# Maximum tiles of 512 keys in an attention block, with the last 64 keys of eight query tiles in one tile

## The edit

Maximum tiles are cut at every 512 keys and no longer at every 448: six whole tiles for each of the 14 query tiles. The 64 keys left over (3136 - 6x512) are computed for eight query tiles side by side in one bank, and for the other six in a second one; each of those matmuls has 64 columns. One reduction then takes eight (or six) groups of 64. That makes 84 + 2 = 86 tiles a unit. The spread over the chunks follows from their number. In the stretch before the first image a tile is placed in the block whose keys complete it.

```diff
-MAXES = QTILES * NBLK
+KBLK = 512
+WHOLE = TOK // KBLK
+REST = TOK - WHOLE * KBLK
+PACK = KBLK // REST
+MAXES = QTILES * WHOLE + -(-QTILES // PACK)
...
 def max_step(m):
 
-    return m % QTILES, m // QTILES
+    if m < QTILES * WHOLE:
+        return range(m % QTILES, m % QTILES + 1), m // QTILES
+    first = (m - QTILES * WHOLE) * PACK
+    return range(first, min(first + PACK, QTILES)), WHOLE
+
+
+def max_keys(m):
+
+    j = max_step(m)[1]
+    return min((j + 1) * KBLK, TOK)
...
-            tiles = [(0, j, q) for q in range(QTILES)]
+            tiles = [(0, m) for m in range(MAXES) if (max_keys(m) - 1) // BLK == j]
...
-        block_max = sb("block_max", [P, 2, QTILES, NBLK])
+        block_max = sb("block_max", [P, 2, QTILES, WHOLE + 1])
...
-            def max_tile(k, q, j, bank):
+            def max_tile(k, m, bank):
 
                 g = k % AUNITS // NBLK
-                for at in range(0, P, QT):
-                    t = q * P + at
-                    ins = mm(PS[at:at + QT, bank, 0:BLK], QP[0:ROWS, Q_SLOTS[k % AUNITS], t:t + QT],
-                             KP[0:ROWS, g, t // BLK, j * BLK:(j + 1) * BLK], start=True, stop=True,
-                             tile_position=(0, at))
+                queries, j = max_step(m)
+                keys = slice(j * KBLK, max_keys(m))
+                width = keys.stop - keys.start
+                for n, q in enumerate(queries):
+                    for at in range(0, P, QT):
+                        t = q * P + at
+                        ins = mm(PS[at:at + QT, bank, n * width:(n + 1) * width],
+                                 QP[0:ROWS, Q_SLOTS[k % AUNITS], t:t + QT], KP[0:ROWS, g, t // BLK, keys],
+                                 start=True, stop=True, tile_position=(0, at))
                 ins.then_inc(max_scores, 1)
...
+            def reduce_tile(k, m, bank):
+                queries, j = max_step(m)
+                width = max_keys(m) - j * KBLK
+                tile = PS[:, bank, 0:len(queries) * width].rearrange("p (q t) -> p q t", t=width)
+                V.tensor_reduce(block_max[:, k % 2, queries.start:queries.stop, j], tile, AX.X,
+                                ALU.max).then_inc(max_read, 1)
...
-                q, j = max_step(m)
-                V.tensor_reduce(block_max[:, k % 2, q, j:j + 1], PS[:, bank, 0:BLK], AX.X, ALU.max).then_inc(max_read, 1)
+                reduce_tile(k, m, MAX_BANK + (k % AUNITS * MAXES + m) % MAX_BANKS)
```

More of the change, by code:

```diff
@@ L260, in front_alone @@
             self.fix(u + 1, 1, "store_v2", j)
-            tiles = [(0, j, q) for q in range(QTILES)]
+            tiles = [(0, m) for m in range(MAXES) if (max_keys(m) - 1) // BLK == j]
             if j in (2, 3):
                 first = (j - 2) * FIRST_STEPS // 2
[L264 to L267, removed]
+                tiles += [(1, m) for m in range(first, first + FIRST_STEPS // 2)]
+            for n, tile in enumerate(tiles):
+                self.place(t + 16 + (4 * period - 4) * n // len(tiles), "first_max", tile)
         self.fix(t + 15, 1, "load_v", 0)
@@ L975, in first_max @@
                 def first_max(i, bank):
-                    k, j, q = i
-                    pe.wait_ge(keys_in[0], 96 * (j + 1))
+                    k, m = i
+                    pe.wait_ge(keys_in[0], 96 * ((max_keys(m) - 1) // BLK + 1))
                     pe.wait_ge(queries_of_unit, 96 * (k + 1))
-                    max_tile(k, q, j, bank)
+                    max_tile(k, m, bank)
                 def gn_mean(bank):
@@ L1174, in score_for_max @@
                 wait(pe, max_read, of(b, 0, AUNITS * MAXES, k * MAXES + m - lag))
-                max_tile(k, *max_step(m), max_bank(k, m))
+                max_tile(k, m, max_bank(k, m))
             do = side(0, 0)
@@ L1506, in first_max @@
                 def first_max(i, bank):
-                    k, j, q = i
+                    k, m = i
                     dve.wait_ge(max_scores, alone.maxima.index(i) + 1)
-                    V.tensor_reduce(block_max[:, k, q, j:j + 1], PS[:, bank, 0:BLK], AX.X, ALU.max).then_inc(max_read, 1)
+                    reduce_tile(k, m, bank)
                 def stats_of(j):
@@ L1691, in take_max @@
                 dve.wait_ge(max_scores, of(b, 0, AUNITS * MAXES, k * MAXES + m + 1))
-                bank = MAX_BANK + (k % AUNITS * MAXES + m) % MAX_BANKS
-                q, j = max_step(m)
-                V.tensor_reduce(block_max[:, k % 2, q, j:j + 1], PS[:, bank, 0:BLK], AX.X, ALU.max).then_inc(max_read, 1)
+                reduce_tile(k, m, MAX_BANK + (k % AUNITS * MAXES + m) % MAX_BANKS)
             def row_maxima(b, k):
```

## The computation

```python
x = x + neighbourhood_attention(group_norm(x))     # 7x7 windows, 16 heads; x is 8 x 128 x 56 x 56
t = tokens(x)                                      # 8 images, 3136 tokens, 128 channels
# the part that the change touches: 8 heads of 16 channels over all 3136 tokens
q, k, v = heads(n @ Wq + bq), heads(n @ Wk + bk), heads(n @ Wv + bv)      # n = layer_norm(t)
weights = softmax(einsum('bhqd,bhkd->bhqk', q, k) / 4)
t = t + merge(einsum('bhqk,bhkd->bhqd', weights, v)) @ Wo + bo
t = t + (layer_norm(t) @ dequantised.T) @ W.T
```

## Where the time went without the edit

| what | value |
|---|---|
| time, median of 3 runs | 9302.65 us (9293.14 to 9307.9) |
| span of the profiled execution | 9305.0 us |
| TensorE matmuls busy | 8705.1 us, 94% |
| TensorE weight loads busy | 4692.7 us, 50% |
| VectorE busy | 7484.8 us, 80% |
| ScalarE busy | 6697.0 us, 72% |
| GpSimd busy | 2837.7 us, 30% |
| busy from 4000 to 5000 us: TensorE, VectorE, ScalarE | 951.20, 809.26, 738.09 us |
| chain of work that ended last, by engine | TensorE 87%, issue 5%, VectorE 3%, ScalarE 2% |

### Profiler output for the unedited kernel

The page is one execution under the profiler, slowest core; times in us unless marked ns, Lnnn a source line. Parts: engine busy times, 40 slices in busy tenths (PEclk is TensorE's granted clock), DMA queues, the critical chain, the costliest instruction groups (busy, mean ns, idle before and its releaser), DMA issues.

```text
span 9305.0 us, 435888 instructions
## 1 busy us (share of the span) xinstructions
PE 8705.1 (94%) x173512; PEld 4692.7 (50%) x173512; DVE 7484.8 (80%) x13786; ACT 6697.0 (72%) x14241; POOL 2837.7 (30%) x2805
## 2 busy tenths in 40 slices
PE   5799999999999999999999999999999999999998
PEld 4445554555545555455554555545555455554543
DVE  6588888888787787888778877888778878789985
ACT  2377777777777777777777777777777777777777
POOL 5524441244303343034330343303432134320000
PEclk8899999999999999999999999999999999999999
DMA  1110101101011010110002000020011200011000
GB/s 44 45 43 20 28 25 41 26 21 27 24 43 26 18 28 24 48 25 20 23 25 55 16 21 24 25 52 17 22 27 27 49 14 25 25 27 30 8 11 8
DMA packets 312360, 257.48 MB, mean 28 GB/s; under 512 B 97244, under 2 KB 303052, under 8 KB 308300
## 3 DMA queue, kind: packets, MB, share of 16 engines
q1 hardware_dynamic: 310348, 229.05, 10.1%
HBM read 136.82 MB, written 78.05 MB: 23 GB/s over the span
## 4 chain that ended last, share of the span: by engine, by line
PE 87%; issue 5%; DVE 3%; ACT 2%; POOL 2%; DMA 1%; SPq 0%; ACTq 0%; DVEq 0%; POOLq 0%
PE PS L1156 23%; PE PS L1224 23%; PE PS L1209 22%; PE PS L966 6%; PE PS L1024 5%; PE PS L1032 4%; PE PS L1042 3%; ACT PB L1440 1%; DVE block_max L1694 1%; PE PS L1016 1%; PE PS L1072 1%; PE PS L998 0%; DVE X L1618 0%; DMA vT_padded<-SC 0%; DVE NM L1565 0%
## 5 line engine op out<-in xcount | busy, mean ns | idle before, releaser
L1694 DVE TENSOR_REDUCE block_max<-PS 128x1 f32<-128x448 f32 x10862 | 6160.8, 617 | 1098.6 <-PE PS L1156 1023.1
L1440 ACT ACTIVATE PB<-PS 128x448 f32<-128x448 f32 (+1 forms) x11200 | 5429.7, 545 | 1678.0 <-PE PS L1209 1645.8
L1209 PE MATMUL PS<-QP,KP 99*32 99x448 bf16 x43904 | 4261.6, 355 | 99.5 <-ACT PB L1440 50.3
L1156 PE MATMUL PS<-KP,QP 96*32 96x448 bf16 x43904 | 4230.6, 357 | 110.5 <-issue 63.3
L1224 PE MATMUL PS<-PB,VA 128*32 128x448 f32 x22400 | 2698.9, 543 | 1.6 <-issue 1.0
L1156 PEld LDWEIGHTS PS<-KP,QP 96*32 96x32 bf16 x43904 | 1389.2, 96 | 1627.2 <-DVE block_max L1694 747.3
L1209 PEld LDWEIGHTS PS<-QP,KP 99*32 99x32 bf16 x43904 | 1402.1, 97 | 1275.1 <-issue 500.4
L872 POOL TENSOR_TENSOR SC<-SC,NM 128x1120 f32<-128x1120 f32 x210 | 433.1, 2062 | 1793.9 <-DVE NM L1565 1793.9
L1224 PEld LDWEIGHTS PS<-PB,VA 128*32 128x32 f32 x22400 | 775.8, 111 | 300.8 <-issue 11.0
L846 POOL TENSOR_TENSOR QB<-Qn,C 128x896 f32<-128x896 f32 x392 | 662.1, 1710 | 11.6 <-ACT Qn L1298 11.6
L1024 PE MATMUL PS<-KR,QB 128*32 128x80 f32 x21952 | 537.6, 235 | 71.5 <-issue 23.1
(11 more groups left out here) (115 smaller groups left out, 4648.7 us busy)
## 6 DMA issues: line engine op xcount, KB each, us to landing
QP<-q_dram SPq DMA_DIRECT2D x672, 56.0 KB, 2.1
VP<-vT_padded SPq DMA_DIRECT2D x448, 70.0 KB
k_dram<-k_parts SPq DMA_DIRECT2D x56, 336.0 KB, 2.8
KP<-k_dram SPq DMA_DIRECT2D x336, 56.0 KB, 2.0
q_dram<-q_parts SPq DMA_DIRECT2D x56, 336.0 KB, 3.6
KP<-k_dram SPq DMA_DIRECT2D x48, 392.0 KB, 6.0
VA<-v_dram SPq DMA_DIRECT2D x16, 816.0 KB, 4.4
vT_padded<-SC SPq DMA_DIRECT2D x112, 112.0 KB
```

What stands on the lines that cost most here:

```text
L1156: ins = mm(PS[at:at + QT, bank, 0:BLK], QP[0:ROWS, Q_SLOTS[k % AUNITS], t:t + QT], KP[0:ROWS, g, t // BLK, j * BLK:(j + 1) * BLK], start=T ...
L1209: ins = mm(PS[k0:k0 + 32, bank, 0:BLK], KP[0:ROWSM, k // NBLK, h, c * P + k0:c * P + k0 + 32], QP[0:ROWSM, Q_SLOTS[k], h * BLK:(h + 1) * B ...
L1440: S.activation(exp_buffer(k, c)[0:n, h, :], PS[0:n, at % ST_BANKS, 0:BLK], ACT.Exp, scale=float(ADIM) ** -0.5).then_inc(exp_done, 1)
L1694: V.tensor_reduce(block_max[:, k % 2, q, j:j + 1], PS[:, bank, 0:BLK], AX.X, ALU.max).then_inc(max_read, 1)
```

## Timing with the edit

About level: a run takes 0.32% less time than it did.

The changed kernel took 9277.05 us (median of 9 runs, 9269.04 to 9294.23). The kernel before, timed beside it on the same chip, took 9307.9 us (median of 9). The ratio is 0.9968 with a 95% interval of 0.9956 to 0.998: faster by 0.3%. The profiled execution of the changed kernel was the longest of its nine, 9294.23 us with a span of 9292.4 us, so the two profiles are only 13 us apart. Two of the 17 executions of the kernel before that were timed beside the moved kernels (further down) took 13070.3 and 27358.9 us, at granted clocks of 0.62 and 0.52, and stand in no comparison.

A forecast was written before the change was run, and what follows sets the result against it. The prediction took TensorE to bound the kernel where the change acts. From 9303 us it took 23 us, 13 from waits for VectorE and 10 from fewer tiles, to reach 9280 us, between 9235 and 9325 us in 8 cases of 10.

The forecast's parts named there:

- TensorE's matmuls and columns stay, so its streaming stays.: Maximum tiles on TensorE: 43904 columns and 392 matmuls a unit before and after, so streaming time was to stay.
- The pace is 0.37 us per tile of 448.: Maximum tiles following score tiles mid-run: four matmuls of 448 columns take 0.37 us, 0.83 ns per column of a tile.
- A 512 reduction takes 683 ns.: VectorE's maximum reductions: 1.03 ns per element plus a fixed part of about 156 ns gives 683 ns for 512.
- VectorE loses 210 us of work.: VectorE over 112 units: fixed parts of 12 reductions a unit fall away, 210 us, nearly all off the path.
- The 2.5% of load: VectorE's load was to fall by 2.5%, while each reduction gets longer and chunks have three or four of them.
- A tenth of all waits of matmuls for VectorE, 130 us, comes back: 13 us.: TensorE's waits for VectorE, about 130 us over the run: a tenth was expected back, a gain of 13 us.
- 12 fewer tiles a unit give 10 us, since a tile costs 0.385 us against a pace of 0.37.: TensorE's maximum tiles: half of a 15 ns excess hangs on each tile, so 1344 fewer tiles give 10 us.
- The short matmuls carry no price; at worst 92 us.: 64-column matmuls on TensorE: 13.3 ns each, unpriced; at worst 14.6 ns more for each of 6272, 92 us, ending at 9372.
- The sum, 9280 us.: Whole kernel: 9303 - 23 = 9280 us; chance 0.45 for faster by over 0.2%, 0.37 within, 0.18 slower.

## Review

### Why the prediction gave the right number on wrong steps

The measured outcome was 0.3% faster, 9277.05 against 9307.9 us. TensorE gets its instructions in blocks of 256, pauses where the next block is not there yet, and behind many pauses its clock stands at half. **The main cause of the outcome is the granted clock: the changed kernel spent less time at the half level. How much time TensorE loses there and in pauses depends more on where its instructions stand against the blocks of 256 than on the tiles.** The mean clock was 0.98222 against 0.97967. That is worth 24 us of a difference of 23 us between the means, with time x clock the same (9115 and 9114 us). The place was tested by itself: with 64 idle instructions ahead of all work the kernel before took 9251.7 us and the changed one 9379.1 us; with 128 they took 9241.7 and 9295.3 us. The sign of the change turned over both times, so the gain is not one that the tiles bring along. In the kernel before 45 of 60 pauses of 1.5 us or more lie at one remainder of 256 instructions between two jumps, or at the jump, and after the move they lie at the same remainders and so at other matmuls.

Two limits belong to this. That the clock of just this pair differs because of the place is inferred from those moves. In the profiles of the pair the pauses for instructions are no shorter (118 us before, 129 us after); the time at the half level behind them fell by 17 us, and by 27 us behind a wait for VectorE once an image, which is no pause for instructions. And the place is not all: with VectorE's reductions cut to 430 and to 224 columns and TensorE's instructions as they were, the mean clock was 0.9777 and 0.9820, against 0.9797.

- *TensorE's matmuls and columns stay, so its streaming stays.* Right: 18.82 us a unit before and 18.86 us after.
- *The pace is 0.37 us per tile of 448.* Wrong by a factor of two. The row came from just behind a pause of 3.7 us (5004.3 to 5008.0 us), where the clock stood at its half level. At the full clock it is 0.192 us. That pause was the one at the loop's jump back. The prediction did not look at the clock of that stretch, nor ask why TensorE had paused, and so passed over what decided.
- *A 512 reduction takes 683 ns.* Right, 684 ns. *VectorE loses 210 us of work.* Mis-sized: 99.6 us. The time of one instruction includes an overlap with the next (617 ns long, 567 ns of busy time), so a fixed part taken from lengths is too long. (The 2.5% of load that the prediction named would be 2.8% by its own 210 us; it was 1.3%.)
- *A tenth of all waits of matmuls for VectorE, 130 us, comes back: 13 us.* Wrong in direction: the whole was 159 us before and 192 us after. Only the maximum tiles' own part fell: their matmuls waited 35.9 us for the reductions before and 8.5 us after, their weight loads 747 and 520 us. Most of the matmuls' part moved to the short value matmuls, which meet the stall once an image in the changed kernel (32.6 us against 4.4). Nor was VectorE's load the cause of the gain. With twice the relief (190 us) given to the kernel before, the time stayed (ratio 1.0007). With 12 short reductions a unit added to the changed kernel, which put VectorE's load back (7466.0 us), the waits stayed at 535 us and the time rose by 8 us of 31 (9285.5 us; ratio 0.9984, against 0.9968 without them, with intervals that overlap). Halving all reductions, 2123 us of work, gave 121 us. At that rate the change's relief is worth about 6 us, an estimate.
- *12 fewer tiles a unit give 10 us, since a tile costs 0.385 us against a pace of 0.37.* Wrong: that busy time counts neighbouring tiles twice, as their matmuls overlap. The starts leave no such cost: 219 - 192 = 27 ns for 64 more columns, and 64 columns at 2.4 GHz are 26.7 ns. What the tiles do give is 0.45 to 0.48 us on a unit without side work (60.05 to 59.57 us, unmoved), and 7 us on the whole last image, at all three places. In the starts of one such unit, a stall of 0.5 us ahead of a maximum tile, in the chunk of a side task of VectorE, is gone. That the new rhythm of three and four tiles a chunk removes it fits the run with VectorE's load put back, which kept this gain on such a unit (59.6 us), but was not tested by itself.
- *The short matmuls carry no price; at worst 92 us.* Nearly right: the two packed tiles take 462 ns where the full-clock pace of 448-column tiles would give 2x192 = 384, so 78 ns more a unit, 9 us in all.
- *The sum, 9280 us.* It met 9277, by luck: it is made of terms of 13 and 10 us of which neither was the cause.

What stays open: where in this pair the clock's difference comes from, and whether the tiles alone are better or worse in the units with side work. At three places the changed kernel took 31 us less, 127 us more and 54 us more than the kernel before; three places are too few to tell a mean from its scatter of tens of microseconds. The longer waits for VectorE and the 3 to 13 us that the first unit starts later speak against the tiles, the shorter last image for them. Also open is whether the packed tiles, which run through 64 and 48 matmul and load instructions in 0.29 and 0.18 us, help to use up the fetched blocks.

### What to carry to other kernels

Before a difference of a few tenths of a per cent is put down to an edit of a long, unrolled program, multiply time by granted clock, and move both versions by some idle instructions: here that alone moved the time by up to 1.1%. A wait that disappears from one line of a profile is not yet time won: look whether another line has it now, then take it away alone and double it, as with the shortened reductions. And read a pace only in a stretch whose clock you have looked at.

### What the hardware showed that was not expected

- TensorE's pauses for instructions lie at one remainder of 256 between two jumps of the program (192, 237, 26, 71, 116, 161 in the kernel before, 45 more from each jump to the next), at other matmuls when the code is moved. They end 2.1 to 3.2 us after a 16 KB packet of the instruction queue begins (38 of 40 before). Many stand in runs of short matmuls: 108 matmuls of 32 columns went through in 1.12 us.
- At the loop's jump back TensorE stood for 4.1 to 5.1 us in the kernel before, for 9.7 to 10.1 us in the changed one, and for 3.0 to 4.1 us in all four moved kernels.
- All 50 stretches at the half clock between 500 and 9200 us in the two kernels follow on a pause of 1.5 us or more, whether it was for instructions or for VectorE; half of such pauses and more have none behind them. With TensorE's instructions the same, the time at the half level in the whole profiled run was 385 us before, 430 us with each maximum reduction cut from 448 to 430 columns, and 346 us with 224 columns; no run shows why.
- VectorE's reductions overlap by some 45 to 50 ns (684 ns long, 639 ns of busy time each; 617 and 567 ns for 448 columns).
